# A cross network over gathered embeddings: group 1's pair products on one engine, a padded first select, four warm-up products, later pairs for group 2

## The chip, the cores and the metric

The kernel runs on one core of one Trainium2 chip. Its time is device microseconds of one execution. The engines are TensorE (PE, matrix products; its weight loads stand apart as PEld), VectorE (DVE), ScalarE (ACT), GpSimd (POOL) and SyncE (SP), whose queue issues most of the transfers (DMA).

## The reference, cut to what matters

512 samples look up one row of 16 numbers in each of 39 tables. The rows are crossed three times with the original rows x0: layer l forms all products of a row of x0 and a row of the layer before, and mixes them with a weight matrix; each layer's result is summed over the 16 positions. The sums and a dense input go through a small network.

```python
e = jnp.stack([tbl_f[ids[:, f]] for f in range(39)], axis=1)       # 512 x 39 x 16
xk = e
for W in (f0, f1, f2):                                             # (39*39, 128), (128*39, 128) twice
    z = jnp.einsum('bfd,bgd->bfgd', e, xk).reshape(b, f * g, d)
    xk = jnp.einsum('bpd,pm->bmd', z, W); outs.append(xk)
z = jnp.sum(jnp.concatenate(outs, axis=1), axis=-1)                # 512 x 384
h = jnp.maximum(jnp.concatenate([z, dense_ctx], axis=1) @ W_top1 + b_top1, 0.0)
h = jnp.maximum(h @ W_top2 + b_top2, 0.0)
y = h @ W_top3
```

## The kernel before, in words

**Tiling.** The samples go in 16 groups of 32; a group is four tiles of 8 samples, so there are 64 tiles (T = 0 to 63). One tile fills 128 positions (8 samples by 16).

**Layer 1 of a group.** Since the first crossing is symmetric, it needs only pairs of rows at a distance of 0 to 19. They are laid out as seven products k = 0 to 6 over up to 117 partitions (three distances of 39 rows; 78 in k = 6). For each k the rows, shifted by k, lie in `pairs`; `factor` holds the other side; one elementwise product overwrites `pairs`, and a matrix product with `w1` adds it up in the bank `l1bank` (`layer1`, line 463). Each matrix product shows as two records in the profile, because the data are fp32. ScalarE then rounds the result to `x1h` and VectorE takes the rest, `x1l` (subtraction, line 867) and the sum over positions. The rows come to their places over a chain of transfers on SP's queue (`spread` and `to_pairs`): the gathered rows to a bounce buffer, to `x0per`, four copies to `x0t`, three to `factor`, seven to `pairs`, each step waiting for the one before.

**Who forms the pair products.** From group 1 on, VectorE forms k = 0, 1, 3 (`VPAIRS`, line 861) and GpSimd k = 2, 4, 5, 6 (`PPAIRS`, line 356). The tables `VPAIRS_IN`, `PPAIRS_IN` and `LAYER1_IN` say in which tile VectorE, GpSimd and TensorE do which k of which group. Group 1: VectorE all three in tile 2, GpSimd all four in tile 1 behind that tile's gathers, TensorE k = 0, 1 in tile 2 and the other five in tile 3.

**Group 0** starts before any of that chain. It is split into two units of 16 samples. Unit 0 (`unit0`, line 426) gets its shifted rows from TensorE: products of 0/1 matrices `shift_factor` and `shift` with the 39 rows of `x0per` (the selects, lines 432 and 435), which VectorE multiplies straight from the banks (`unit0_pairs`). Unit 1 uses the chain of transfers; its seven products are VectorE's in tile 1 (line 833), its layer 1 is at line 459.

**One tile on TensorE.** The second crossing is ten groups of features q = 0 to 9 (`tile`, line 491). Each is three products into one of five banks: x1h by w2h, x1h by w2l, x1l by w2h (lines 511 to 513). Behind q = 8 comes the slot: the layer-1 products due in this tile, transposes of the next group's x0 (line 416), part of the top network and the product `gbank` for the third crossing of the tile before (line 487). q = 9 follows. A bank is free again when ScalarE (q = 0, 2, 3, 5, 6, 8; line 701) or VectorE (q = 1, 4, 7, 9; line 907) has scaled it.

**One tile on VectorE** is eight steps, in which it scales its banks and adds ScalarE's products; extra work is put in before a step:

```python
STEPS = [("scale", [1, 0]), ("scale", [4]), ("add", [2, 3]), ("add", [5]), ("scale", [7]),
         ("add", [6]), ("scale", [9]), ("add", [8])]
SIDE_BEFORE = 6
```

GpSimd then folds the tile's two sums (lines 364 to 371) and goes on with gathers and its pair products, all in one program order: `fold(T)`, then gathers and products of tile T.

**Weights of layer 2.** They arrive in three pieces; ScalarE rounds a piece to `w2h` (`w2_high`, line 647), VectorE forms `w2l` (`w2_low`, line 810). In tile 0 TensorE waits for piece 1 ahead of q = 3 and for piece 2 ahead of q = 6. ScalarE asks for the last two pieces after the rows of unit 0 are in `x0per`.

**The start of TensorE.** Before `unit0` it runs six products of no use (`keep_busy(6)`, line 599; twelve records).

Of the kernel before, what the change touches and what calls it, by code (L numbers as in the profile page):

```python
# [5 lines left out]
B, F0, D, M = 512, 39, 16, 128  # L6
# [7 lines left out]
GB = 32  # L14
# [45 lines left out]

UNIT1_IN, UNIT1_BEFORE = 1, 3

LAYER1_IN = {2: (1, [0, 1]), 3: (1, [2, 3, 4, 5, 6])}
VPAIRS_IN = {2: (1, VPAIRS)}
PPAIRS_IN = {1: (1, PPAIRS)}
for group in range(2, NGROUPS):
    T0 = GT * (group - 1)
    if group < 4:
        LAYER1_IN.update({T0: (group, [0, 1]), T0 + 1: (group, [2, 3]), T0 + 2: (group, [4, 5, 6])})  # L70
        VPAIRS_IN.update({T0 - 1: (group, [0, 1]), T0: (group, [3])})
        PPAIRS_IN.update({T0 - 1: (group, [2]), T0: (group, [4, 5, 6])})
        continue
    LAYER1_IN.update({T0 - 1: (group, [0]), T0: (group, [1, 2]), T0 + 1: (group, [3, 4]), T0 + 2: (group, [5, 6])})
    VPAIRS_IN.update({T0 - 2: (group, [0]), T0 - 1: (group, [1]), T0: (group, [3])})
    PPAIRS_IN.update({T0 - 2: (group, [2]), T0 - 1: (group, [4]), T0: (group, [5, 6])})
LAST_L1 = {T: group for T, (group, ks) in LAYER1_IN.items() if ks[-1] == NK - 1}
X0P_IN = {2: 1}
X0P_IN.update({GT * (group - 1) + 1: group for group in range(2, NGROUPS)})
GATHERS_FIRST = (2, range(0, 3))  # L80
GATHERS_IN = {0: (2, range(3, 7)), 1: (2, range(7, FPL)), 2: (3, range(0, 5)), 3: (3, range(5, FPL))}
for group in range(4, NGROUPS):
    for i, ks in enumerate([range(0, 2), range(2, 5), range(5, 7), range(7, FPL)]):
        GATHERS_IN[GT * (group - 3) + i] = (group, ks)
# [33 lines left out]
def build(nc, t):  # L118
# [3 lines left out]
    with ctx:  # L122
        def sb(name, shape, dt=fp32):
            return ctx.enter_context(nc.sbuf_tensor(name, shape, dt))

        def sem(name):
            return ctx.enter_context(nc.semaphore(name))
# [4 lines left out]
        row_ids = sb("row_ids", [128, (NGROUPS - 1) * FPL], i32)  # L132
        rows = sb("rows", [128, 2, FPL, D])
        unit_rows = sb("unit_rows", [128, UNIT_GATHERS, D])
        x0per = sb("x0per", [F0, 2, GB, D])
        factor = sb("factor", [SPT * F0, 2, 512])
        pairs = sb("pairs", [SPT * F0, 2, NK, 512])
        x0pos = sb("x0pos", [128, 2, GT, FP])
# [26 lines left out]
        h2 = sb("h2", [128, 2, CH])  # L165
        y = sb("y", [1, B])
        ident = sb("ident", [128, 128])
        shift = sb("shift", [F0, PER])
        shift_factor = sb("shift_factor", [F0, SPT * F0])
        rowmask = sb("rowmask", [128, TB])  # L170

        ybank = [ctx.enter_context(nc.psum_tensor(f"ybank{i}", [128, 512], fp32)) for i in range(RING)]
# [7 lines left out]
        unit_rows_in = [sem(f"unit_rows_in{u}") for u in range(NU)]  # L180
        unit_bounced = [sem(f"unit_bounced{u}") for u in range(NU)]
        unit_in = [sem(f"unit_in{u}") for u in range(NU)]
        shift_step, shifted_full, factor_ready = sem("shift_step"), sem("shifted_full"), sem("factor_ready")
        rows_in = [sem("rows_in0"), sem("rows_in1")]
        bounced = [sem("bounced0"), sem("bounced1")]
        x0_in = [sem("x0_in0"), sem("x0_in1")]
# [41 lines left out]

        def multiplied(group, k):

            if group == 0:
                return vpairs_ready, NK + k + 1
            if k in VPAIRS:
                return vpairs_ready, NU * NK + (group - 1) * len(VPAIRS) + VPAIRS.index(k) + 1
            return ppairs_ready, (group - 1) * len(PPAIRS) + PPAIRS.index(k) + 1

        def gram_rows(c):

# [4 lines left out]
        def _(sp):  # L243
# [4 lines left out]
            def spread_unit(u):  # L248
                first, n, lanes, gathers = UNITS[u]
                at = sum(g for *_, g in UNITS[:u])  # L250
                sp.wait_ge(unit_rows_in[u], 16 * gathers)
                sp.dma_start(t["unit_bounce"][u], unit_rows[0:n * lanes, at:at + gathers, :].rearrange("p f d -> p (f d)")
                             ).then_inc(unit_bounced[u], 16)
                sp.wait_ge(unit_bounced[u], 16)
                sp.dma_start(x0per[0:F0, 0, first:first + n, :],
                             t["unit_bounce"][u].rearrange("(b l) (f d) -> b (l f) d", l=lanes, d=D)[:, 0:F0, :]
                             .rearrange("b f d -> f b d")).then_inc(unit_in[u], 16)
                if u == 1:
                    sp.wait_ge(unit_in[u], 16)
                    to_pairs(0, first, n)  # L260
# [68 lines left out]
        def _(pool):  # L329
# [66 lines left out]
            gather(*GATHERS_FIRST)  # L396
            for T in range(NCH * TPC - 1):
                fold(T)
                if T in PPAIRS_IN and T >= GT:
                    multiply_pairs(*PPAIRS_IN[T])  # L400
                if T in GATHERS_IN:
                    gather(*GATHERS_IN[T])
                if T in PPAIRS_IN and T < GT:
                    multiply_pairs(*PPAIRS_IN[T])

        @block.tensor
        def _(pe):
# [18 lines left out]
            def unit0():  # L426

                n = UNITS[0][1] * D
                x0 = x0per[0:F0, 0, 0:n // D, :].rearrange("p b d -> p (b d)")  # L430
                pe.wait_ge(unit_in[0], 16)
                nc.tensor.matmul(ybank[-1][0:SPT * F0, 0:n], shift_factor[:], x0, start=True, stop=True
                                 ).then_inc(shifted_full, 1)
                for k in range(NK):
                    nc.tensor.matmul(ybank[k // 2][0:SPT * F0, k % 2 * n:(k % 2 + 1) * n],
                                     shift[:, k:k + SPT * F0], x0, start=True, stop=True).then_inc(shifted_full, 1)
                x0_transposed(0, range(0, n // 128)).then_inc(x0p_full, 1)
                for k in range(NK):
                    m = PAIR_ROWS[k]
                    pe.wait_ge(vpairs_ready, k + 1)  # L440
                    last = nc.tensor.matmul(l1bank[:, 0:n], w1[0:m, k, :], pairs[0:m, 0, k, 0:n],  # L441
                                            start=(k == 0), stop=(k == NK - 1))
                last.then_inc(l1_full, 1)
# [153 lines left out]
            def keep_busy(matmuls):  # L597
                for _ in range(matmuls):
                    nc.tensor.matmul(gbank[:], w1[:, 0, :], w1[:, 0:4, :].rearrange("p k m -> p (k m)"),  # L599
                                     start=True, stop=True)  # L600
# [1 line left out]
            pe.wait_ge(const_step, CONSTS)  # L602
            pe.wait_ge(shift_step, 7)
            pe.wait_ge(w1_step, 2)
            keep_busy(6)
            unit0()

            def finish(c):
# [177 lines left out]
        @block.vector  # L786
        def _(dve):
            dve.sem_inc(acc_step, NSTEPS)
            nc.vector.memset(x0diag[:, 1, :, :, :], 0.0).then_inc(diag_zero, 1)
            nc.vector.memset(w1t[0:F0, 0, :], 0.0).then_inc(w1_step, 1)  # L790

            dve.wait_ge(const_step, CONSTS)
            for start in range(0, PER, F0):
                n = min(F0, PER - start)
                nc.vector.tensor_copy(shift[:, start:start + n], ident[0:F0, 0:n]).then_inc(shift_step, 1)
            dve.wait_ge(shift_step, 4)
            for j, start in enumerate(FACTOR_START):
                nc.vector.tensor_copy(shift_factor[:, j * F0:(j + 1) * F0], shift[:, start:start + F0]
# [75 lines left out]
            def tile(T):  # L874
# [15 lines left out]
                for n, (kind, used) in enumerate(STEPS):  # L890
                    if T == UNIT1_IN and n == UNIT1_BEFORE:
                        unit1_pairs()
                    if T == UNIT1_IN and n == SIDE_BEFORE:
                        unit_layer1(1)
                    if n == SIDE_BEFORE and T in VPAIRS_IN:
                        multiply_pairs(*VPAIRS_IN[T])
                    if n == SIDE_BEFORE and T in LAST_L1 and i == GT - 1:
                        layer1(LAST_L1[T])
                    if step_before(n):
                        dve.wait_ge(acc_step, done + step_before(n))  # L900
                    if kind == "scale":
                        q = used[0]
                        start = product(used[1]) if len(used) > 1 else scaled[:, slot, :]
                        dve.wait_ge(y_ready, T * NQ + (q + 1))
                        for j, f in enumerate(GROUPS[q]):
                            cols = slice(j * M, (j + 1) * M)
                            last = nc.vector.scalar_tensor_tensor(  # L907
                                out=scaled[:, slot, cols], in0=ybank[q % RING][:, cols],
                                scalar=x0pos[:, p, i, f:f + 1],
                                in1=start[:, cols], op0=ALU.mult, op1=ALU.add)  # L910
                    else:
                        terms = [product(q) for q in used]
                        last = nc.vector.tensor_tensor(  # L913
                            added[:, slot, :], terms[0], terms[1] if len(terms) > 1 else added[:, slot, :], ALU.add)
                    last.then_inc(acc_step, 1)
# [15 lines left out]

            w2_low(0)
            unit0_pairs()
            w2_low(1)
            unit_layer1(0)
            w2_low(2)
            diagonal(0)
            for T in range(NCH * TPC):
                if T == UNITS[1][0] // TB:
                    diagonal(1)  # L940
                tile(T)
                if T in LAST_L1 and T % GT < GT - 1:
                    layer1(LAST_L1[T])
# [67 lines left out]
```

## Time and profile before

| | |
|---|---|
| runs | 668.85, 669.56, 675.18 us; median 669.56 us |
| profiled execution | 673.81 us, of it 672.0 us span from the first to the last instruction |
| busy | PE 648.4 us (96%), DVE 523.7 (78%), ACT 490.3 (73%), POOL 434.3 (65%) |
| chain that ended last | PE 93%, DVE 3%, ACT 2%, DMA 1% |
| mean granted TensorE clock | 0.990 of 2.4 GHz |

All times of single events are microseconds from the start of the span. Neighbouring instructions of one engine overlap in the records by some 0.08 us, so a run of instructions is best measured from start to start. A granted clock of 1.00 is 2.4 GHz, 0.50 is 1.2 GHz.

### The profile page before, as it was taken

To read this page: it belongs to the slowest core of one execution; us is meant where nothing else is said; L and a number is where in the kernel's file an instruction comes from. 1 tells how busy PE (TensorE), PEld (TensorE's weight loads), DVE (VectorE), ACT (ScalarE), POOL (GpSimd) and SP (SyncE) were. 2 spreads that over 40 slices of the span, in tenths; PEclk is the share of its full clock that TensorE was granted. 3 is DMA by queue.
4 is the path that set the end of the run, shared out by engine and by line. 5 is a ranking of instruction groups with operands and counts; after the bars stand their busy time and mean duration, and the time that the engine had idled before them with its cause. 6 is when DMAs were issued, how large, how long until landed. Compare 5 with 4: busy or idle time off the path is not lost.

```text
span 672.0 us, 10949 instructions
## 1 busy us (share of the span) xinstructions
PE 648.4 (96%) x2900; PEld 497.3 (74%) x2900; DVE 523.7 (78%) x1327; ACT 490.3 (73%) x1677; POOL 434.3 (65%) x420
## 2 busy tenths in 40 slices
PE   4995999999999999999999999999999999999997
PEld 1673677777777778778777877777777787777876
DVE  3696789897886888887897888878796887887770
ACT  1582778787886777777887768778787777878871
POOL 7775796978876676765778676667768662442210
PEclk9896999999999999999999999999999999999999
DMA  4643229241414050230404123040411303000000
GB/s 116 151 131 100 73 62 284 63 119 21 124 14 132 3 139 5 46 99 13 133 2 121 24 58 88 13 133 3 112 34 34 111 14 129 1 6 1 2 0 1
DMA packets 64908, 45.64 MB, mean 68 GB/s; under 512 B 36437, under 2 KB 47647, under 8 KB 64846
## 3 DMA queue, kind: packets, MB, share of 16 engines
q1 hardware_dynamic: 54335, 40.25, 21.6%
q0 software_dynamic: 5120, 1.32, 2.0%
q10 hardware_dynamic: 5391, 3.37, 1.8%
q8 instruction: 23, 0.38, 0.2%
q14 instruction: 39, 0.32, 0.1%
HBM read 38.47 MB, written 5.22 MB: 65 GB/s over the span
## 4 chain that ended last, share of the span: by engine, by line
PE 93%; DVE 3%; ACT 2%; DMA 1%; issue 1%; ACTq 0%; DVEq 0%
PE ybank L511 21%; PE ybank L513 21%; PE ybank L512 21%; PE l1bank L470 13%; PE gbank L487 6%; PE aux L559 5%; PE gbank L599 1%; ACT prod L701 1%; PE aux L586 1%; DVE pairs L861 1%; PE gbank L416 1%; PE l1bank L441 1%; DVE scaled L907 1%; DMA prod<-in_w1b 1%; DVE added L913 0%
## 5 line engine op out<-in xcount | busy, mean ns | idle before, releaser
L701 ACT ACTIVATE prod<-ybank,x0pos 128x128 f32<-128x128 f32 x1536 | 416.6, 384 | 67.9 <-PE ybank L513 41.4
L511 PE MATMUL ybank<-w2h,x1h 128*128 128x512 f32 (+1 forms) x640 | 262.9, 411 | 1.8 <-DVE x1l L840 1.1
L907 DVE SCALAR_TENSOR_TENSOR scaled<-ybank,x0pos,scaled 128x128 f32<-128x128 f32 x704 | 199.1, 343 | 81.5 <-PE ybank L513 80.9
L513 PE MATMUL ybank<-w2h,x1l 128*128 128x512 f32 (+1 forms) x640 | 247.2, 386 | 0.0
L512 PE MATMUL ybank<-w2l,x1h 128*128 128x512 f32 (+1 forms) x640 | 246.8, 386 | 0.0
L345 POOL DMA_INDIRECT rows<-in_table,row_ids x150 | 171.6, 1144 | 38.8 <-issue 33.4
L364 POOL TENSOR_TENSOR both<-scaled,added 128x512 f32<-128x512 f32 x63 | 82.2, 1304 | 159.2 <-DVE added L913 158.9
L913 DVE TENSOR_TENSOR added<-prod,added 128x512 f32<-128x512 f32 x192 | 142.8, 744 | 7.1 <-ACT prod L701 5.8
L511 PEld LDWEIGHTS ybank<-w2h,x1h 128*128 128x128 f32 x640 | 120.6, 189 | 31.8 <-DVE scaled L907 4.0
L512 PEld LDWEIGHTS ybank<-w2l,x1h 128*128 128x128 f32 x640 | 120.6, 188 | 25.6 <-issue 0.2
L513 PEld LDWEIGHTS ybank<-w2h,x1l 128*128 128x128 f32 x640 | 120.4, 188 | 23.3
L470 PE MATMUL l1bank<-pairs,w 117*128 117x512 f32 (+1 forms) x210 | 100.6, 597 | 6.9 <-DVE pairs L861 6.9
L356 POOL TENSOR_TENSOR pairs<-pairs,factor 117x512 f32<-117x512 f32 (+1 forms) x60 | 87.8, 1476 | 0.0
L907 DVE SCALAR_TENSOR_TENSOR scaled<-ybank,x0pos,prod 128x128 f32<-128x128 f32 x256 | 71.9, 343 | 20.1 <-ACT prod L701 12.3
L686 ACT COPY gram<-gbank 128x320 f32<-128x320 f32 x64 | 47.4, 740 | 26.5 <-PE gbank L487 26.5
L470 PEld LDWEIGHTS l1bank<-pairs,w 117*128 117x128 f32 (+1 forms) x210 | 39.7, 190 | 35.6 <-issue 25.9
L913 DVE TENSOR_TENSOR added<-prod 128x512 f32<-128x512 f32 x64 | 64.9, 1014 | 0.3 <-issue 0.3
L366 POOL TENSOR_TENSOR both<-both 128x256 f32<-128x256 f32 x63 | 47.5, 753 | 4.9
L559 PEld LDWEIGHTS aux<-gram,w 128*128 128x128 f32 x312 | 38.7, 192 | 12.8 <-issue 11.5
L487 PE MATMUL gbank<-x0diag,x 128*128 128x320 f32 x128 | 47.7, 454 | 0.5 <-DVE x L929 0.5
L559 PE MATMUL aux<-gram,w 128*128 128x128 f32 x312 | 39.0, 275 | 0.8 <-ACT gram L686 0.8
L371 POOL TENSOR_TENSOR x<-both 128x128 f32<-128x128 f32 x63 | 34.7, 551 | 4.9
(76 smaller groups left out, 244.6 us busy)
## 6 DMA issues: line engine op xcount, KB each, us to landing
pairs<-x0t SPq DMA_DIRECT2D x90, 234.0 KB
x0t<-x0per SPq DMA_DIRECT2D x45, 78.0 KB
factor<-x0t SPq DMA_DIRECT2D x45, 78.0 KB
gram<-in_f ACTq DMA_DIRECT2D x3, 832.0 KB, 7.2
rows<-in_table,row_ids POOLq DMA_INDIRECT x150
pairs<-x0t SPq DMA_DIRECT2D x15, 156.0 KB
x0diag<-x0pos SPq DMA_DIRECT2D x120, 10.0 KB
bounce<-rows SPq DMA_DIRECT2D x15, 80.0 KB, 1.6
```

Of the source, the lines that this page charges most:

```text
L345: nc.gpsimd.indirect_dma_start(rows[:, p, k, :], None, t["table"], bass.IndirectOffsetOnAxis(ap=row_ids[:, at:at + 1].bitcast(u32), axis=0 ...
L356: nc.gpsimd.tensor_tensor(pairs[0:n, p, k, :], pairs[0:n, p, k, :], factor[0:n, p, :], ALU.mult).then_inc(ppairs_ready, 1)
L364: nc.gpsimd.tensor_tensor(both[:], scaled[:, slot, :], added[:, slot, :], ALU.add).then_inc(joined, 1)
L470: last = nc.tensor.matmul(l1bank[:], w1[0:n, k, :], pairs[0:n, p, k, :], start=(k == 0), stop=(k == NK - 1))
L487: nc.tensor.matmul(gbank[:, 0:TB * FP], x2[:, i, :], x0diag[:, group % 2, i, :, :].rearrange("p r f -> p (r f)"), start=True, stop=True).t ...
L511: nc.tensor.matmul(out, x1h[:, p, pos], high, start=True, stop=False)
L512: nc.tensor.matmul(out, x1h[:, p, pos], low, start=False, stop=False)
L513: nc.tensor.matmul(out, x1l[:, p, pos], high, start=False, stop=True).then_inc(y_ready, 1)
L559: last = nc.tensor.matmul(out, w3[:, f, :], right, start=(f == 0), stop=(f == F0 - 1))
L701: done = nc.scalar.activation(prod[:, n % PRODS, j * M:(j + 1) * M], ybank[q % RING][:, j * M:(j + 1) * M], ACT.Copy, scale=x0pos[:, p, i, ...
L907: last = nc.vector.scalar_tensor_tensor(out=scaled[:, slot, cols], in0=ybank[q % RING][:, cols], scalar=x0pos[:, p, i, f:f + 1], in1=start ...
L913: last = nc.vector.tensor_tensor(added[:, slot, :], terms[0], terms[1] if len(terms) > 1 else added[:, slot, :], ALU.add)
```

## The change

- Group 1's seven pair products are all VectorE's: k = 0, 1, 2 in tile 2 ahead of step 4, k = 3 in tile 2 ahead of step 6, k = 4, 5, 6 in tile 3 ahead of step 3. TensorE takes k = 0, 1, 2 in tile 2 and 3 to 6 in tile 3. GpSimd forms none of them.
- Group 2's pair products come one tile later on both engines (VectorE k = 0, 1 in tile 4 and 3 in tile 5; GpSimd k = 2 in tile 4 and 4, 5, 6 in tile 5, now always ahead of the tile's gathers), and its layer 1 moves from tiles 4, 5, 6 (2, 2 and 3 products) to tiles 5 and 6 (3 and 4).
- Group 2's gathers stand as 4, 4 and 2 instead of 3, 4 and 3 (before tile 0's fold, behind it, behind tile 1's).
- `x0per`, `shift` and `shift_factor` have 128 partitions instead of 39. VectorE clears the part of `x0per` that unit 0 uses first thing (the transfer into it waits for that), and the selects of unit 0 read all 128 rows. The transposes still read 39.
- `keep_busy(6)` ahead of unit 0 becomes `keep_busy(4)`.
- On VectorE unit 0's `x1l` comes ahead of piece 1 of `w2l`, and the first `diagonal` moves from ahead of tile 0 to ahead of tile 1.

```diff
+PAIRS1_BEFORE = {(2, 4): [0, 1, 2], (2, 6): [3], (3, 3): [4, 5, 6]}
-LAYER1_IN = {2: (1, [0, 1]), 3: (1, [2, 3, 4, 5, 6])}
-VPAIRS_IN = {2: (1, VPAIRS)}
-PPAIRS_IN = {1: (1, PPAIRS)}
+LAYER1_IN = {2: (1, [0, 1, 2]), 3: (1, [3, 4, 5, 6])}
+VPAIRS_IN = {}
+PPAIRS_IN = {}
...
+    if group == 2:
+        LAYER1_IN.update({T0 + 1: (group, [0, 1, 2]), T0 + 2: (group, [3, 4, 5, 6])})
+        VPAIRS_IN.update({T0: (group, [0, 1]), T0 + 1: (group, [3])})
+        PPAIRS_IN.update({T0: (group, [2]), T0 + 1: (group, [4, 5, 6])})
+        continue
...
-GATHERS_FIRST = (2, range(0, 3))
+GATHERS_FIRST = (2, range(0, 4))
...
-        x0per = sb("x0per", [F0, 2, GB, D])
+        x0per = sb("x0per", [128, 2, GB, D])
...
+                if u == 0:
+                    sp.wait_ge(x0per_zero, 1)
...
-                x0 = x0per[0:F0, 0, 0:n // D, :].rearrange("p b d -> p (b d)")
+                x0 = x0per[:, 0, 0:n // D, :].rearrange("p b d -> p (b d)")
...
-            keep_busy(6)
+            keep_busy(4)
...
+            nc.vector.memset(x0per[:, 0, 0:UNITS[0][1], :], 0.0).then_inc(x0per_zero, 1)
...
+                    if (T, n) in PAIRS1_BEFORE:
+                        multiply_pairs(1, PAIRS1_BEFORE[T, n])
...
             w2_low(0)
             unit0_pairs()
+            unit_layer1(0)
             w2_low(1)
-            unit_layer1(0)
             w2_low(2)
-            diagonal(0)
             for T in range(NCH * TPC):
+                if T == 1:
+                    diagonal(0)
```

## Rows read from the trace of the kernel before

**Rows 1.** Waits of PE, 0 to 110 us: who waited, for whom; total, times, longest
```profile
PE l1bank L470 <- DVE pairs L861: 6.9, 2, 4.5
```
**Rows 2.** Waits of PE, 77 to 640 us, the whole answer
```profile
PE ybank L511 <- DVE x1l L867: 0.3, 1, 0.3
```
**Rows 3.** Timeline of DVE and POOL, 54 to 60 us: start, duration, engine, line, operation
```profile
54.03 5.79 DVE L861 TENSOR_TENSOR pairs<-pairs,factor 117x512 f32<-117x512 f32 x1
...
54.35 4.92 POOL L356 TENSOR_TENSOR pairs<-pairs,factor 117x512 f32<-117x512 f32 x4
```
**Rows 4.** Line 861 over the whole span: ns min/median/max, first and last start
```profile
L861 DVE TENSOR_TENSOR pairs<-pairs,factor x45: 677/683/5786, 53.4 to 586.6; 117x512 f32<-117x512 f32 x45
```
**Rows 5.** Windows, PE alone: length, busy (records), granted clock, DMA share, GB/s
```profile
17.40:21.00 3.60, 3.60 (x18) 1.00 1.16 311
21.50:24.50 3.00, 3.00 (x9) 0.50 0.62 138
...
59.50:66.00 6.50, 6.12 (x15) 0.52 0.35 96
```
**Rows 6.** Chain that ended last, 8 to 30 us: start, length, engine, tile, line
```profile
9.44 7.92 PE gbank L599 x12
...
26.05 0.38 ACT x1h L666
...
26.45 0.43 DVE x1l L840
```
**Rows 7.** Timeline of PEld, weight loads of the fillers at the higher pace
```profile
15.06 0.19 PEld L599 LDWEIGHTS gbank<-w 117*128 117x128 f32 x1 [0.24 <-issue]
...
16.35 0.19 PEld L599 LDWEIGHTS gbank<-w 117*128 117x128 f32 x1 [0.24 <-issue]
```
**Rows 8.** Timeline of ACT and its queue, 15 to 23 us
```profile
15.09 1.29 ACTq L638 DMA_DIRECT2D gram<-in_f  x2
...
21.26 1.58 ACT L647 CAST w2h<-gram 128x1664 fp32r<-128x1664 f32 x1
```
**Rows 9.** Timeline of PE: selects, unit 0's layer 1, unit 1's layer 1
```profile
17.82 3.18 PE L435 MATMUL ybank<-x0per,shift 39*117 39x256 f32 x14
...
21.03 4.98 PE L441 MATMUL l1bank<-pairs,w 117*128 117x256 f32 x14
...
41.02 3.19 PE L459 MATMUL l1bank<-pairs,w 117*128 117x256 f32 x14
```
**Rows 10.** Timeline of DVE, 8 to 45 us, in brackets idle before and releaser
```profile
8.16 1.14 DVE L806 TENSOR_TENSOR w<-w,prod 117x896 f32<-117x896 f32 x1 [4.45 <-DMA prod<-in_w1b]
...
27.94 1.89 DVE L810 TENSOR_TENSOR w2l<-gram,w2h 128x1664 fp32r<-128x1664 f32 x1 [0.72 <-ACT w2h L647]
...
38.58 1.13 DVE L907 SCALAR_TENSOR_TENSOR scaled<-ybank,x0pos,scaled 128x128 f32<-128x128 f32 x4 [0.27 <-PE ybank L513]
```
**Rows 11.** Chain that ended last, 45 to 97 us, tiles 2 to 6
```profile
45.44 0.51 PE ybank L511
...
51.80 0.41 DVE scaled L907 x2
...
75.81 0.60 ACT x1h L682
...
77.18 0.50 PE ybank L511
...
83.60 1.72 PE l1bank L470 x4
...
94.24 0.37 PE gbank L416 x4
...
95.87 0.23 PE ybank L511
```
**Rows 12.** Timeline of SP's queue: group 1's seven pair transfers
```profile
44.88 2.89 SPq L275 DMA_DIRECT2D pairs<-x0t  x7
```
**Rows 13.** Timeline of POOL: group 2's k = 4, 5, 6
```profile
93.32 4.22 POOL L356 TENSOR_TENSOR pairs<-pairs,factor 117x512 f32<-117x512 f32 x3
```

More of the change, by code:

```diff
@@ L61 @@
 UNIT1_IN, UNIT1_BEFORE = 1, 3
-LAYER1_IN = {2: (1, [0, 1]), 3: (1, [2, 3, 4, 5, 6])}
-VPAIRS_IN = {2: (1, VPAIRS)}
-PPAIRS_IN = {1: (1, PPAIRS)}
+UNIT_GROUPS = 2
+PAIRS1_BEFORE = {(2, 4): [0, 1, 2], (2, 6): [3], (3, 3): [4, 5, 6]}
+LAYER1_IN = {2: (1, [0, 1, 2]), 3: (1, [3, 4, 5, 6])}
+VPAIRS_IN = {}
+PPAIRS_IN = {}
 for group in range(2, NGROUPS):
     T0 = GT * (group - 1)
-    if group < 4:
+    if group == 2:
[3 more added lines that the diff above has]
+        continue
+    if group == 3:
         LAYER1_IN.update({T0: (group, [0, 1]), T0 + 1: (group, [2, 3]), T0 + 2: (group, [4, 5, 6])})
@@ L79 @@
 X0P_IN.update({GT * (group - 1) + 1: group for group in range(2, NGROUPS)})
-GATHERS_FIRST = (2, range(0, 3))
-GATHERS_IN = {0: (2, range(3, 7)), 1: (2, range(7, FPL)), 2: (3, range(0, 5)), 3: (3, range(5, FPL))}
+GATHERS_FIRST = (2, range(0, 4))
+GATHERS_IN = {0: (2, range(4, 8)), 1: (2, range(8, FPL)), 2: (3, range(0, 5)), 3: (3, range(5, FPL))}
 for group in range(4, NGROUPS):
@@ L167, in build @@
         ident = sb("ident", [128, 128])
-        shift = sb("shift", [F0, PER])
-        shift_factor = sb("shift_factor", [F0, SPT * F0])
+        shift = sb("shift", [128, PER])
+        shift_factor = sb("shift_factor", [128, SPT * F0])
         rowmask = sb("rowmask", [128, TB])
@@ L182, in build @@
         unit_in = [sem(f"unit_in{u}") for u in range(NU)]
-        shift_step, shifted_full, factor_ready = sem("shift_step"), sem("shifted_full"), sem("factor_ready")
+        x0per_zero, shift_step, shifted_full, factor_ready = sem("x0per_zero"), sem("shift_step"), sem("shifted_full"), sem("factor_ready")
         rows_in = [sem("rows_in0"), sem("rows_in1")]
@@ L229, in multiplied @@
         def multiplied(group, k):
-            if group == 0:
-                return vpairs_ready, NK + k + 1
+            if group < UNIT_GROUPS:
+                return vpairs_ready, (group + 1) * NK + k + 1
             if k in VPAIRS:
-                return vpairs_ready, NU * NK + (group - 1) * len(VPAIRS) + VPAIRS.index(k) + 1
-            return ppairs_ready, (group - 1) * len(PPAIRS) + PPAIRS.index(k) + 1
+                return vpairs_ready, (UNIT_GROUPS + 1) * NK + (group - 2) * len(VPAIRS) + VPAIRS.index(k) + 1
+            return ppairs_ready, (group - 2) * len(PPAIRS) + PPAIRS.index(k) + 1
         def gram_rows(c):
@@ L398, in _ @@
                 fold(T)
-                if T in PPAIRS_IN and T >= GT:
+                if T in PPAIRS_IN:
                     multiply_pairs(*PPAIRS_IN[T])
@@ L402, in _ @@
                     gather(*GATHERS_IN[T])
-                if T in PPAIRS_IN and T < GT:
-                    multiply_pairs(*PPAIRS_IN[T])
         @block.tensor
@@ L794, in _ @@
                 n = min(F0, PER - start)
-                nc.vector.tensor_copy(shift[:, start:start + n], ident[0:F0, 0:n]).then_inc(shift_step, 1)
+                nc.vector.tensor_copy(shift[:, start:start + n], ident[:, 0:n]).then_inc(shift_step, 1)
             dve.wait_ge(shift_step, 4)
```

## The prediction

> **What bounds the kernel now.** The page's chain of waits is nearly all TensorE, so the first question is where that engine idles. Read its waits in two stretches. From 77 us to 640 us the whole list is one wait of 0.3 us [rows 2]: there time is only removed by removing TensorE work, and the change removes none. What it can win lies before 77 us, and whatever is won there is carried to the end undiminished, as long as no new wait arises.
>
> In the first 110 us the wait for VectorE's pair products stands out, 6.9 us in two times [rows 1]. The timeline shows why: VectorE's product k = 1 of group 1 starts at 54.03 and takes 5.79 us, while GpSimd runs its four products of that group from 54.35 for 4.92 us [rows 3]. The median of this line is 683 ns and only this one is long [rows 4]: VectorE was kept out of the operands until GpSimd's last product was done. Then read the clock by windows: from 59.5 to 66 us TensorE is at it nearly all the time with 0.52 granted, the 1.2 GHz level [rows 5]; before that it had been mostly idle. The stall is paid twice.
>
> There is a second drop. From 17.4 to 21.0 TensorE is busy without a gap at 1.00, with the selects over 39 rows; from 21.5 to 24.5 it runs at 0.50 [rows 5]. Fourteen records of 256 columns took 3.18 us for the selects (39 rows) and 3.19 us for unit 1's layer 1 (117 rows): rows cost no time. Unit 0's layer 1, the same fourteen, took 4.98 us [rows 9].
>
> **The change, part by part.**
>
> *Fillers.* They run from 9.44 for 7.92 us, to 17.36 [rows 6]. ScalarE asks for the last weight pieces at 15.09, which it does behind the arrival of unit 0's rows [rows 8], so 2.27 us of them are run for nothing. At the end their weight loads stand (16.35 - 15.06)/3 = 0.43 us apart, one a record [rows 7]; four records less are 1.72 us, and the selects start at 15.64, still behind the arrival. Bounds: 0 (if the clock rises so late that the rows are there long after) and 2.27. I take **-1.72**.
>
 Bounds 0 and -1.79. The clearing of `x0per` is on VectorE ahead of a 4.45 us idle [rows 10], and the transfer that waits for it is issued only after the gathers: nothing. Without that cover it would cost at most what it takes, and the 39 against 128 rows in VectorE's small copies none.
>
> *ScalarE in between.* Its rounding of weight piece 1 began at 21.26 and took 1.58 us [rows 8], with no idle before it, so the piece had landed by then, when exactly is not shown. Unit 0's layer 1 now ends some 3.5 us earlier, at 22.5; if the rounding still starts at 21.26 it holds `x1h` to 22.84. Bounds 0 and 0.35; **+0.2**.
>
> *x1l ahead of w2l, diagonal later.* VectorE's work between unit 0's `x1l` (26.45 [rows 6]) and unit 1's, which releases TensorE at 45.44 [rows 11], grows by one `w2_low`, 1.89 us, some 1.8 from start to start. It fills the 0.72 us idle before the piece at 27.94 and the 0.27 before the bank at 38.58 [rows 10], with some 0.15 of overlap; the diagonal stays inside the stretch. VectorE has hardly other idle there, so this comes out as **+0.65** at tile 2; bounds 0.3 and 1.1. TensorE's q = 3 of tile 0 meets piece 1 about on time: both come some 2.5 us behind the start of `x1l`.
>
> *Group 1's pairs.* Tile 2 starts at 45.44 and tile 4 at 77.18: 31.74 us [rows 11]. The new two tiles from rows of tiles 4 and 5. Nine groups from 77.18 to 83.60 are 6.42 us, or 6.15 in a tile that does not begin with a wait; two layer-1 products are 1.72, so 0.86 each; transposes, `gbank` and q = 9 are 95.87 - 94.24 = 1.63 [rows 11]. VectorE reaches the place ahead of step 4 at 51.80 [rows 11]; its products cost 0.60 each from start to start, so k = 0 is ready at 52.4, and TensorE, done with q = 8 at 51.86, waits 0.65; k = 1 and 2 keep ahead of it. Tile 2: 6.42 + 0.65 + 2.58 + 1.63 = 11.28. Tile 3: 6.15 + four products 3.44, then the same tail that leads from 75.8 to 77.18 over `x1h` and `x1l`, 1.39 = 10.98; VectorE has three products more but waited 3 us for that tail before. Sum 22.3, so **-9.5**; it holds both the stall and the low clock. Bounds: the pair transfers are issued from 44.88 for 2.89 us [rows 12], and VectorE now asks for k = 0 about 3 us earlier, near 48.8. No row shows their landing. If it waits, step 4 and the banks behind it wait too; 2 us of that at most, since even at 53.4 there was no wait.
>
> *Group 2 and the queues.* GpSimd does one gather more ahead of tile 0's fold; that fold is next wanted by the `gbank` product behind unit 1's 3.19 us layer 1 [rows 9], so it is hidden, and without that cover it would cost one gather. Group 2's gathers end earlier, hence SP's bounce too; behind those nothing is delayed. What loses slack are group 2's own products: k = 4, 5, 6 took 4.22 us [rows 13] and were due a tile later, now they are due in the very next slot. There they began at 93.32, 6.9 us after TensorE's tile 5 (86.38: 83.60 + 1.72 + 1.06 for `gbank` and q = 9), with one product of 1.3 us ahead of the fold that will not stand there; so 5.6 us into tile 6 at most, and k = 6 is ready at 9.8. TensorE's slot comes at 6.15 and wants k = 6 at 8.7: a wait of up to 1.1, less if the fold comes sooner. **+0.5**; bounds 0 and 3.4 (rival D).
>
> **Sum**: -1.72 - 1.79 + 0.2 + 0.65 - 9.5 + 0.5 = -11.7 from the profiled execution's 673.81 us (span 672.0): **662.1 us**. That execution stands 4.25 us above the median of 669.56; the runs go from 668.85 to 675.18, and a lockout of VectorE that comes out shorter in some executions would do that. Since the change takes the stall away whatever its length, I hold to 662.1, which is 1.1% under the median.
>
> **The rivals.**
>
> *B. The clock still drops after the selects.* The 128 rows then win nothing and the 1.79 us stay: 663.9. For it: no row shows a 128-row product of zeros keeping the clock. Against: the change from 39 to 117 rows was followed by the rise [rows 5, 9]. The Trainium skill speaks for this rival: "TensorE: Matmul & The Clock Gate", section "What's actually happening", lets the clock follow how busy the engine has been and says nothing of rows. By that alone filling rows changes nothing, though it would not have lowered the clock after a stretch with no gap either; the trace disagrees with it there.
>
> *C. The 4.25 us are not the lockout* but something that this execution alone had; all steps hold and the result lies that much lower, 657.9. Against: they fit the stall well.
>
> *D. The lockout moves to group 2.* GpSimd's three products now end just before the slot, beside VectorE's two-operand additions of tile 6. If those are shut out for all 4.22 us [rows 13], as k = 1 was for four products [rows 3], VectorE loses some 3.4 us beyond its idle, and layer 1 does not cover it: 665.5. Against: these three ran beside such additions before without a TensorE wait. The Trainium skill, "SBUF — State Buffer", section "Who interferes with whom", has the loser blocked for one instruction of the other engine; rows 3 show four. By the page the price of D would be about one product and the time 663.
>
> *E. The clock does not rise in time.* The paces say that it rose near 14.5, 5 us after the fillers' start; the four now end at 15.64. In an execution where the rise comes behind that point and the padded selects don't count, selects take 3.18 longer, layer 1 loses the 1.79 and 1.4 more (6.38 at half clock against 4.98), and six groups of tile 0 at double 0.68 cost 4.1: 662.1 + 10.5 = 672.6, slower than before. For it: only 1.1 us are in hand. Against: layer 1's 117 rows brought the clock back within it [rows 5].
>
> **How the numbers follow.** Forecast 0.55, B 0.16, C 0.14, D 0.10, E 0.05. The range 657.0 to 666.5 takes in the forecast with its bounds, B, C and D; E and what I have not thought of stay out. 1% is about what a measurement of this kernel can tell from no change; the border for faster is 662.86. Of the forecast's 0.55 some 0.43 lie under it, all of C, 0.05 of B and D: 0.62. Slower by over 1% (676.3) is the end of E and the unforeseen, 0.04; the rest, 0.34, is within.
>
> **What would show it.** Fillers: the selects start near 15.6. Rows: 1.00 granted from 19 to 23 us and layer 1 of unit 0 in 3.2. Order: `x1h` near 22.6, tile 2 starting near 42.8. Pairs: seven products of 0.68 us, a TensorE wait of 0.7 in tile 2 and no low clock after it, tile 4 near 65. Group 2: at most 0.5 us of waiting in tiles 5 and 6. I am wrong if VectorE waits for transfers in tile 2, if the window behind the selects shows 0.50, or if TensorE waits between 65 and 100 us.

## The result and the profile after

| | before | after |
|---|---|---|
| median | 673.69 us (20 runs, 668.57 to 675.18) | 667.03 us (20 runs, 664.78 to 669.02) |
| profiled execution | 673.81 us, span 672.0 | 667.09 us, span 665.4 |
| ratio of the compared runs | | 0.992, 95% interval 0.9901 to 0.9938 |

The change makes the kernel faster, by 0.8% in the ratio of the compared runs (0.6 to 1.0%). The forecast was 662.1 us with a range up to 666.5; the gain is a little over half of the one that was worked out, and 667.03 lies just above the range. With 20 runs the median of before is not the 669.56 us of its first three, but that of the profiled execution: seven runs lie at 668.6 to 670.0, thirteen at 673.3 to 675.2. Of the 20 runs of the changed kernel thirteen have a mean granted clock of 1.000 or 0.999, the profiled one among them, and seven one of 0.997, with a median 1.2 us above that of the thirteen: in those seven the clock fell somewhere, and no profile of them shows where.

Where the 6.7 us come from is read from when TensorE starts a tile, the first record of q = 0 in the timeline (before: 45.44 and 77.18 in [rows 11]):

| start of tile | before | after | after less before |
|---|---|---|---|
| 0 | 26.93 | 24.14 | -2.79 |
| 2 | 45.44 | 45.05 | -0.38 |
| 4 | 77.18 | 67.69 | -9.49 |
| 7 | 105.51 | 98.74 | -6.77 |
| 63 | 641.69 | 635.02 | -6.67 |

The start wins 2.8 us and tiles 0 and 1 give 2.4 of them back; tiles 2 and 3 win 9.1; tiles 4 to 6 give 2.7 back; from tile 7 to the end nothing moves. The waits of TensorE in the first 110 us of the changed kernel, to be set against [rows 1] (lines of the changed kernel are 8 to 12 higher: 478 is layer 1, 467 that of unit 1, 366 and 871 the pair products on GpSimd and VectorE, 843 those of unit 1):

```profile
PE l1bank L478 <- POOL pairs L366: 1.7, 2, 1.5
PE l1bank L467 <- DVE pairs L843: 1.5, 1, 1.5
PE ybank L519 <- DVE x1l L850: 1.2, 2, 0.9
PE l1bank L478 <- DVE pairs L871: 0.8, 1, 0.8
```

The 6.9 us of before are 0.8; what [rows 3] showed is gone, and so is the low clock behind it [rows 5]. The windows of TensorE (length, busy, granted clock, DMA share, GB/s):

```profile
16.30:19.80 3.50, 3.50 (x18) 1.00 1.01 241
19.90:23.20 3.30, 3.30 (x16) 1.00 1.14 267
54.00:60.00 6.00, 6.00 (x28) 1.00 0.28 53
60.00:66.00 6.00, 6.00 (x21) 1.00 0.51 148
```

In their place stand two waits that before did not have: 1.5 us for unit 1's products in tile 1, 1.7 for GpSimd's products in tiles 5 and 6. The first, in the timelines of VectorE and of GpSimd, 36 to 43 us (start, duration; line 925 is the addition, 374 to 381 are the fold of tile 0), VectorE first:

```profile
36.43 1.12 DVE L919 SCALAR_TENSOR_TENSOR scaled<-ybank,x0pos,scaled 128x128 f32<-128x128 f32 x4
37.47 1.83 DVE L925 TENSOR_TENSOR added<-prod 128x512 f32<-128x512 f32 x1
39.23 3.20 DVE L843 TENSOR_TENSOR pairs<-pairs,factor 117x256 f32<-117x256 f32 x7
```

and GpSimd in the same stretch:

```profile
36.48 0.94 POOL L355 DMA_INDIRECT rows<-in_table,row_ids  x1 [0.30 <-issue]
37.43 1.31 POOL L374 TENSOR_TENSOR both<-scaled,added 128x512 f32<-128x512 f32 x1
38.82 1.06 POOL L376 TENSOR_TENSOR both<-both 128x256 f32<-128x256 f32 x1
39.96 0.52 POOL L381 TENSOR_TENSOR x<-both 128x128 f32<-128x128 f32 x1
```

VectorE is done with tile 0 at 34.5, but GpSimd is still in its gathers until 37.42, one more than before. So the fold starts just as VectorE comes to an addition of two operands, which takes 1.83 us (0.84 in the kernel before, 0.68 undisturbed), and goes on beside unit 1's seven products, 3.20 us instead of 2.42. In the kernel before the fold ran from 37.27 to 39.9, nearly all of it beside VectorE's scalings, which kept their 1.12 us, four at a time. The second loss, in the timeline of GpSimd, 75 to 97 us:

```profile
75.25 2.54 POOL L355 DMA_INDIRECT rows<-in_table,row_ids  x1 [0.31 <-issue]
...
80.42 1.30 POOL L374 TENSOR_TENSOR both<-scaled,added 128x512 f32<-128x512 f32 x1
...
83.69 1.26 POOL L366 TENSOR_TENSOR pairs<-pairs,factor 117x512 f32<-117x512 f32 x1
...
92.03 4.64 POOL L366 TENSOR_TENSOR pairs<-pairs,factor 117x512 f32<-117x512 f32 x3
```

and in that of TensorE, its layer-1 products of tile 5:

```profile
81.61 1.88 PE L478 MATMUL l1bank<-pairs,w 117*128 117x512 f32 x4
85.01 1.12 PE L478 MATMUL l1bank<-pairs,w 117*128 117x512 f32 x2 [1.52 <-POOL pairs L366]
```

Tile 3's gathers end only at 80.4, tile 4's fold behind them at 83.7, k = 2 at 84.96; TensorE had wanted it at 83.5 and waited 1.52 us.

### The profile page after: what moved, and what is told of

It is laid out like the page before. It is cut to its first block, busy times and chain, and to the rows that moved or that the text cites. A ratio compares the mean times of both kernels' runs of the same rounds, so it can differ in the third digit from the quotient of the medians.

```text
span 665.4 us, 10944 instructions
## 1 busy us (share of the span) xinstructions
PE 644.2 (97%) x2896; PEld 493.7 (74%) x2896; DVE 522.2 (78%) x1332; ACT 489.2 (74%) x1677; POOL 435.5 (65%) x416
## 4 chain that ended last, share of the span: by engine, by line
PE 89%; DVE 3%; POOL 3%; ACT 2%; issue 1%; DMA 1%; ACTq 0%; DVEq 0%; POOLq 0%
PE ybank L519 20%; PE ybank L521 20%; PE ybank L520 19%; PE l1bank L478 13%; PE gbank L495 5%; PE aux L567 5%; DVE scaled L919 1%; ACT prod L709 1%; PE aux L594 1%; POOL rows L355 1%; PE gbank L607 1%; PE gbank L424 1%; POOL pairs L366 1%; DMA prod<-in_w1b 1%; DVE added L925 1%
## 5 line engine op out<-in xcount | busy, mean ns | idle before, releaser
L919 DVE SCALAR_TENSOR_TENSOR scaled<-ybank,x0pos,scaled 128x128 f32<-128x128 f32 x704 | 199.2, 344 | 80.4 <-PE ybank L521 79.8
L355 POOL DMA_INDIRECT rows<-in_table,row_ids x150 | 177.6, 1184 | 38.8 <-issue 34.1
L366 POOL TENSOR_TENSOR pairs<-pairs,factor 117x512 f32<-117x512 f32 (+1 forms) x56 | 82.6, 1486 | 0.0
L925 DVE TENSOR_TENSOR added<-prod 128x512 f32<-128x512 f32 x64 | 67.0, 1046 | 0.0
```

The source lines that it names most:

```text
L355: nc.gpsimd.indirect_dma_start(rows[:, p, k, :], None, t["table"], bass.IndirectOffsetOnAxis(ap=row_ids[:, at:at + 1].bitcast(u32), axis=0 ...
L366: nc.gpsimd.tensor_tensor(pairs[0:n, p, k, :], pairs[0:n, p, k, :], factor[0:n, p, :], ALU.mult).then_inc(ppairs_ready, 1)
L919: last = nc.vector.scalar_tensor_tensor(out=scaled[:, slot, cols], in0=ybank[q % RING][:, cols], scalar=x0pos[:, p, i, f:f + 1], in1=start ...
L925: last = nc.vector.tensor_tensor(added[:, slot, :], terms[0], terms[1] if len(terms) > 1 else added[:, slot, :], ALU.add)
```

## The experiments

All times are medians of runs. Each changed kernel was timed beside the kernel before on the same chip. The changed kernel itself had 667.03 us once and 666.21 another time, and the medians of before went from 670.09 to 673.97, as its two groups of runs came in different shares; so the ratio to before and the distances between tile starts in the profile carry the verdicts. Theory throughout: the lost 5 us are operands shut out in tile 1 and GpSimd late in tiles 5 and 6.

**Tile 1: the gathers ahead of the fold.** Two kernels, the changed one with fewer of group 2's gathers ahead of tile 0's fold:

```diff
-GATHERS_FIRST = (2, range(0, 4))
-GATHERS_IN = {0: (2, range(4, 8)), 1: (2, range(8, FPL)), ...
+GATHERS_FIRST = (2, range(0, 3))                                      # 3, 4, 3
+GATHERS_IN = {0: (2, range(3, 7)), 1: (2, range(7, FPL)), ...
+GATHERS_FIRST = (2, range(0, 2))                                      # 2, 4, 4, the other kernel
+GATHERS_IN = {0: (2, range(2, 6)), 1: (2, range(6, FPL)), ...
```

> The changed kernel with group 2's gathers at 3, 4, 3 again. Theory (operands shut out): the extra gather holds tile 0's fold on GpSimd until 37.43 us, where it meets VectorE's two-operand additions and unit 1's pair products; without it the fold starts near 36.2, meets less of them, and TensorE's wait for unit 1's products falls from 1.5 us to 0.5 or less; tile 2 starts 1 to 2 us sooner, total about 665.5. Rival (order on VectorE): the time goes because piece 1 of w2l now stands behind x1l; then tile 2 starts at 45.0 as with the change and the total stays at 667.0.

> The changed kernel with group 2's gathers at 2, 4, 4: two fewer ahead of tile 0's fold. Theory (operands shut out): the fold begins right behind VectorE's tile 0, near 34.6, and is over before the addition at 37.5; addition 0.7 us instead of 1.83, seven products 2.4 instead of 3.2, tile 2 starts near 43.0, total about 665.0. Rival (order on VectorE): no change, 667.0.

Measured: 3, 4, 3: 666.21 us, ratio 0.9899 (0.9864 to 0.9934); 2, 4, 4: 665.65 us, 0.9914 (0.9878 to 0.9951). The intervals do not tell them from the changed kernel's 0.992, but the profiles do. From tile 0 to tile 2 are 20.9 us with the change, 19.8 with 3, 4, 3 and 19.2 with 2, 4, 4. TensorE's wait for unit 1's products is 1.5, 0.4 and none. The timeline of VectorE with 2, 4, 4:

```profile
36.79 0.94 DVE L925 TENSOR_TENSOR added<-prod 128x512 f32<-128x512 f32 x1
37.65 2.42 DVE L843 TENSOR_TENSOR pairs<-pairs,factor 117x256 f32<-117x256 f32 x7
```

and of GpSimd, the fold of tile 0:

```profile
33.95 1.87 POOL L374 TENSOR_TENSOR both<-scaled,added 128x512 f32<-128x512 f32 x1 [0.52 <-DVE added L925]
35.90 0.74 POOL L376 TENSOR_TENSOR both<-both 128x256 f32<-128x256 f32 x1
36.72 0.46 POOL L381 TENSOR_TENSOR x<-both 128x128 f32<-128x128 f32 x1
```

The fold now waits for VectorE and not for gathers, and is over when the products begin: 2.42 us. The order of VectorE is the same in all three kernels, so the rival cause falls. The extra gather itself is worth 1.1 us (20.9 to 19.8); the 0.6 that are left with 3, 4, 3 need another cause, which is taken up below.

**Tile 5: group 2's layer 1.** The changed kernel with another split over tiles 5 and 6:

```diff
-        LAYER1_IN.update({T0 + 1: (group, [0, 1, 2]), T0 + 2: (group, [3, 4, 5, 6])})
+        LAYER1_IN.update({T0 + 1: (group, [0, 1]), T0 + 2: (group, [2, 3, 4, 5, 6])})
```

> The changed kernel with group 2's layer 1 split as k = 0, 1 in tile 5 and 2 to 6 in tile 6. Theory (GpSimd late): the wait of 1.5 us for k = 2 in tile 5 goes, tile 6 covers it; tile 7 starts some 1.5 to 2.2 us sooner, total about 665.2. Rival (GpSimd is the bound of tiles 5 and 6 whatever the split): TensorE waits the same time in tile 6 instead, total 667.0.

Measured: 665.22 us, ratio 0.9913 (0.9882 to 0.9943). From tile 4 to tile 7 are 29.7 us instead of 31.0 (before: 28.3 with the same seven products); the wait for GpSimd falls from 1.7 to 0.3 us, and the longest of tile 3's gathers took the same in both profiles (2.54 and 2.53 us). It is the split that held TensorE, not GpSimd whatever the split.

**Both mends.**

> The changed kernel with both mends together: gathers 2, 4, 4 and group 2's layer 1 as 2 and 5 products. If the two losses are separate, as told by theory (operands shut out in tile 1, GpSimd late in tile 5), their gains add: about 1.7 + 1.3 us, 664.0. Rival: group 2's gathers, now later by two, make GpSimd later again in tile 5, and only one of the gains is kept: 665.3.

> Both mends once more on the same chip as the changed kernel: 662.9, some 4 us less than the changed kernel beside it.

> The changed kernel as it is, on the same chip as the others of this call, to set them against: 667.0.

Measured: 662.94 us, ratio 0.9842 (0.982 to 0.9865). Again on another chip, 663.52 us beside 666.21 us (665.53 to 666.92) of the changed kernel: 2.7 us less than it, where 4 were expected, its ten runs there being 0.8 us faster than the twenty above. In both profiles tile 0 to 2 takes 19.2 us and tile 4 to 7 28.8; GpSimd no longer stands among the waits of TensorE, which in the first of them are (besides the start):

```profile
PE ybank L519 <- DVE x1l L850: 1.1, 2, 0.9
PE l1bank L478 <- DVE pairs L871: 0.8, 1, 0.8
PE ybank L519 <- DVE scaled L919: 0.4, 1, 0.4
PE ybank L519 <- DVE x1l L877: 0.3, 1, 0.3
```

Both gains are kept. From tile 4 to 7 there is 0.9 us more than the split alone gave, and that is not the work of a mend: one of tile 3's gathers, the third, took 2.53 or 2.54 us in nine of the twelve profiles of the changed kernel and its variants, and 1.33 or 1.34 in three, both of these among them. With both mends and VectorE's old order (below) it took 2.54 us, and tile 4 to 7 took 29.7 us as with the split alone. The changed kernel with nothing but 39 rows undone (below) is the third with the short gather, and has 29.9 us from tile 4 to 7 instead of 31.0; its timeline of GpSimd, to be set against the gather at 75.25 above:

```profile
75.05 1.33 POOL L355 DMA_INDIRECT rows<-in_table,row_ids  x1 [0.30 <-issue]
```

So that gather's length alone is worth about 1 us, and why it differs stays open. The version with both mends beats both kernels. That its profiled execution took 662.19 us, the time forecast for the change, confirms nothing: two mends were needed for it.

**Group 1's pairs alone**, on the kernel before (`PAIRS1_BEFORE`, the entries of group 1 in the three tables and the counts of the change; nothing else):

> The kernel before with group 1's pair products all on VectorE as in the change, and nothing else of it. Theory: from tile 2's to tile 4's start 22.6 us instead of 31.7; but group 2's products k = 0, 1, still asked for in tile 3, now come some 3 us before their transfers have landed, VectorE waits for them ahead of group 1's x1l, and only about 6 of the 9 us are kept: 667.5 against an execution of before at 674. Rival (the landing is early enough): all 9 us, 664.5.

Measured: 666.70 us, ratio 0.9941 (0.9913 to 0.9969). The lockout is gone. VectorE waits 1.3 us for the transfer of group 2's k = 0, and TensorE 2.1 us for the x1l behind it, as the theory had it; its waits of TensorE begin with this one:

```profile
PE ybank L513 <- DVE x1l L869: 2.1, 1, 2.1
```

Here the profiled execution has both tiles in 24.4 us (before 31.7, the change 22.6). Behind the wait the clock falls, and tile 4 takes 10.6 us instead of the 9.0 of before; the window of TensorE:

```profile
71.00:75.00 4.00, 3.99 (x11) 0.57 0.69 188
```

From tile 2 to tile 7 this kernel takes 54.3 us in its profile, the change 53.7, before 60.1. So asking later for group 2's pairs saves the wait and the drop of the clock behind it, and, as the change does it, loses most of that again in tiles 4 to 6. By the medians this one part (666.70 us, 0.9941) is not told from the whole change (667.03 us, 0.992): the other parts together bring no more than some tenths of a per cent.

**GpSimd's products apart**, on the kernel before:

```diff
-PPAIRS_IN = {1: (1, PPAIRS)}
+PPAIRS_FIRST = {1: (1, [2, 4])}                 # ahead of tile 1's gathers
+PPAIRS_IN = {1: (1, [5, 6])}                    # behind them
```

> The kernel before with GpSimd's four products of group 1 in two pairs, k = 2, 4 ahead of tile 1's gathers and 5, 6 behind them; VectorE still forms 0, 1, 3 in tile 2. Theory (VectorE is shut out by products that run back to back): VectorE's product k = 1 falls between them or beside one pair, 0.7 to 3.2 us instead of 5.8, TensorE's wait in tile 2 falls from 6.9 to 3 us or less; total 667 or less. Rival (k = 1 waits for something else, its transfer): 5.8 us and the total of before.

Measured: 670.80 us, ratio 0.9961 (0.994 to 0.9983). VectorE's three products take 1.88 us together in its timeline:

```profile
54.83 1.88 DVE L864 TENSOR_TENSOR pairs<-pairs,factor 117x512 f32<-117x512 f32 x3
```

k = 1 had waited for GpSimd and not for a transfer: the products now run beside gathers (54.51 to 58.78). But TensorE still waits 3.2 us. Of the 6.9 us of [rows 1] only the second wait was the lockout; the first is for k = 0, which VectorE forms only ahead of step 6. In the kernel before, the timeline of TensorE:

```profile
54.26 1.10 PE L470 MATMUL l1bank<-pairs,w 117*128 117x512 f32 x2 [2.41 <-DVE pairs L861]
59.88 2.08 PE L470 MATMUL l1bank<-pairs,w 117*128 117x512 f32 x2 [4.52 <-DVE pairs L861]
```

That first wait stays, and the first two of GpSimd's products add 0.8 us to it, since they now delay an addition of VectorE in front (1.49 us, from 51.75, instead of 0.69). The clock still falls behind the wait (0.50 granted from 55.5 to 62), and tile 2 to 4 takes 29.5 us: without the lockout, but with the products in their old place, only 2.2 of the 9.1 us are won, and the total falls short of the 667 expected.

**The kernel before, three more profiles**, to see an execution of its lower cluster:

> The kernel before once more, for a second profile of it. Theory (the lockout has two lengths): an execution near 674 shows VectorE's product k = 1 at 5.8 us, one near 669.5 shows it at 2 to 3 us, since VectorE gets in behind the first of GpSimd's four products. Rival (the spread is the clock): k = 1 is at 5.8 us in both and the difference of some 4.5 us lies in stretches at 0.50.

> As the run before, once more, so that both lengths may be seen: theory 2 to 3 us for k = 1 near 669.5 and 5.8 us near 674; rival 5.8 us in both.

> The kernel before once more, for a profile of an execution near 669.5. Theory: k = 1 at 2 to 3 us there. Rival: 5.8 us there too, and the spread of before lies elsewhere.

Measured: 674.81, 675.69 and, timed, 674.48 us. In each profile the three products took 6.99 us, as in the first; none of the profiled executions was one near 669.5. What is different there stays open.

**The start of TensorE**: six fillers again; 39 rows again; both.

```diff
-            keep_busy(4)
+            keep_busy(6)                                                          # fillers
-                x0 = x0per[:, 0, 0:n // D, :].rearrange("p b d -> p (b d)")
+                x0 = x0per[0:F0, 0, 0:n // D, :].rearrange("p b d -> p (b d)")    # rows; shift and shift_factor alike
```

> The changed kernel with six fillers again. Theory (the fillers only delay the selects): the two more end 0.9 to 1.7 us later, by the pace at which they run, and the whole is that much longer, about 668.2. Rival (the fillers buy the clock): with four the clock is lower through later work in some executions, with six it is not, and the total is 667.0 or less.

> The changed kernel with the selects reading 39 rows again (the clearing of the rest stays). Theory (rows count for the clock): 0.50 granted behind the selects, unit 0's layer 1 near 5 us instead of 3.23, total about 668.7. Rival (the clock follows busy time alone, as the Trainium skill's page on the clock gate has it): layer 1 stays at 3.23 and the total at 667.0.

> The changed kernel with both edits at TensorE's start undone: six fillers and selects over 39 rows. Theory (either edit alone keeps the clock up, only both undone let it fall): 0.50 granted behind the selects and layer 1 of unit 0 at 4 to 5 us in most executions, total about 668.8. Rival (the start's clock does not hang on either edit): layer 1 at 3.3 us in most, total within 0.7 of the changed kernel's.

Measured: 666.76, 666.69 and 668.34 us. Each edit undone alone costs nothing that these runs can tell (no run of the changed kernel stood beside these two), against both theories: with six fillers the selects start 2.7 us later in the profile (18.8 against 16.1, 1.1 of it a later arrival of the weights), but tile 2 only 1.04 later, since a later tile 0 escapes the collision (19.2 us from tile 0 to 2); with 39 rows the clock stayed up in the profile, layer 1 at 3.29 us. With both undone it falls, 668.34 us against the changed kernel's 666.21 on the same chip; the windows of TensorE in that kernel, selects and layer 1:

```profile
19.00:22.30 3.30, 3.30 (x18) 1.00 1.11 303
22.50:25.50 3.00, 3.00 (x8) 0.51 0.47 105
```

Of its ten runs seven have a mean granted clock of 0.997 or less, with six fillers alone one of ten, with 39 rows alone three of ten, and of the changed kernel's runs none of the ten beside it and seven of the twenty above. So the clock falls less often where one edit is left in, and no gain of the second shows. But that is no rule. The kernel with GpSimd's products apart has six fillers and 39 rows too, and in its profile the clock held; its layer 1 of unit 0 in TensorE's timeline:

```profile
23.30 3.29 PE L444 MATMUL l1bank<-pairs,w 117*128 117x256 f32 x14
```

What decides whether the clock falls behind the selects is not shown.

**VectorE's old order at the start** (piece 1 of `w2l` ahead of `x1l`, diagonal ahead of tile 0), on the changed kernel and on both mends:

> The changed kernel with VectorE's old order at the start (piece 1 of w2l ahead of unit 0's x1l, diagonal ahead of tile 0). Theory (the order gives little): tile 0 starts about 1 us later, tile 2 within 0.5 us of the changed kernel's, since VectorE has the same work between; total 667.0, within 0.7. Rival (the order is what lost tile 2): tile 2 starts 1 us or more sooner, total 666.0.

> Both mends (gathers 2, 4, 4; group 2's layer 1 as 2 and 5) with VectorE's old order at the start. Theory (x1l ahead is worth something once nothing else holds tile 1): 0.5 to 1 us longer than both mends with the new order, 663.6. Rival (the order is worth nothing): 662.9.

Measured: 666.00 us, ratio 0.9881 (0.9852 to 0.9911), tile 2 starting at 46.2, not sooner; and with both mends 662.99 us beside 663.52 with the new order. The profiled execution of the first, 668.66 us, is the longest of its four runs: the fold of tile 0, from 39.20 on, met unit 1's products there, which took 4.58 us instead of 2.42, so the collision is there in the old order too. And with four fillers and 128 rows the clock fell all the same, not behind the selects but in tile 0:

```profile
24.80:28.10 3.30, 3.17 (x8) 0.50 0.18 21
```

The new order did not cause the loss in tile 1, and is worth nothing that can be measured. With both mends the old order takes 18.5 us from tile 0 to tile 2 and the new 19.2: it only moves piece 1 behind the start of tile 0.

## Why the prediction was wrong, point by point

Predicted against the profiled execution of before, measured from the tile starts:

| step | predicted | measured |
|---|---|---|
| start to tile 0: fillers, rows, ScalarE | -1.72 - 1.79 + 0.2 = -3.3 | -2.8 |
| VectorE's order, tile 0 to tile 2 | +0.65 | +2.4 |
| group 1's pairs, tile 2 to tile 4 | -9.5 | -9.1 |
| group 2 and the queues, tile 4 to tile 7 | +0.5 | +2.7 |
| the rest | 0 | +0.1 |
| sum | -11.7 | -6.7 |

*Group 1's pairs* was right in mechanism and size: the wait of 0.65 us in tile 2 came as 0.8, VectorE's products took 0.63 each, no transfer was waited for, and the low clock went with the stall. That GpSimd's products held VectorE is shown by the two kernels on before. One reading has to be set right: the 6.9 us were told as the lockout's, and 2.4 of them were the wait for k = 0. The sum did not suffer, since it was built from the new places of the products, step 4 among them, but how much of the gain is the earlier place's and how much the other engine's is not shown: no run moved the place alone.

*The step that failed most plainly* is the sentence on the extra gather: "that fold is next wanted by the `gbank` product ..., so it is hidden, and without that cover it would cost one gather". The reader of the fold's result was looked up, and it did not wait. What was not looked up is what runs on VectorE at the fold's new time. The collision that [rows 3] showed for the pair products was known, and here a fold and an addition met in the same way: against before it cost 1.0 us on the addition and 0.8 on the products, on the engine that TensorE then waits for in tile 1. So a term put at 0 came to 1.7 us. The kernels with fewer gathers ahead give it back: with 2, 4, 4 there are 19.2 us between the tiles, which is 0.7 over before, where +0.65 had been said for the order alone. Putting back the one gather (3, 4, 3) gives only 1.1 of the 1.7. The rest goes with another thing that the sum left out: tile 0 now starts sooner, so VectorE comes sooner to the steps that a fold behind its gathers collides with. With six fillers the gathers stand as 4, 4, 2 too, but tile 0 starts at 26.85, the fold (37.35) waits for VectorE and not for gathers, and the way takes 19.2 us. In the second profile of the changed kernel tile 0 starts at 23.02, 1.1 us sooner than in the first, the fold only at 37.87; unit 1's products take 4.96 us, and tile 2 starts only 0.5 sooner (44.53). So part of what the start wins is given back in tile 1.

*Group 2's products* were said to lose slack, with +0.5 and the bound of 3.4, and that step failed by size: 2.7. The working had only tile 6 as the narrow place, a "wait of up to 1.1". It was tile 5: the five gathers of tile 3 took 7.9 us (72.48 to 80.40), one of them 2.54, so tile 4's fold began only when TensorE was 5.4 us into tile 5, and k = 2 came 1.5 us late. Where that one gather took 1.33 us instead, the wait for GpSimd was 0.6 us in all and the loss 1.6 (29.9 against 28.3), so some 1.1 of the 2.7 hang on one gather's length. Moving the layer-1 products out of tile 4 had made that tile shorter, 7.3 us, less than GpSimd needs for five gathers and a fold. What was counted is the products' new slot, not the work of GpSimd ahead of them against the shortened tile.

*The start* came 0.5 us short because the four fillers ran nearly all at the low pace, 6.67 us for eight records, and the selects began at 16.13 and not at 15.64. Layer 1 fell from 4.98 to 3.29 us [rows 9]; that the 128 rows are needed for it is not so, since it took 3.29 us over 39 rows too. The Trainium skill's "TensorE: Matmul & The Clock Gate", section "What's actually happening", has the clock follow how busy the engine has been recently. That fits the profile with four fillers and 39 rows, where the clock stayed up, and not the one with six and 39, where TensorE was as busy and the clock fell. No run here says why.

*The rivals.* B did not come in any profile of the changed kernel; where the clock fell in its runs at 0.997 is not shown. C is refuted in that the 4.25 us are nothing that one execution alone had: thirteen of 20 runs of before lie there. What they are stays open. That the lockout is shorter in the faster runs, as the sum assumed, is not shown either, since none of them was profiled. D named the right engine pair and the wrong place: in tile 6 the three products of GpSimd, 4.64 us, made VectorE's additions 1.51 and 1.64 us without a TensorE wait for them; the shutting-out that cost time was tile 1's fold. There the addition waited for one instruction of GpSimd, as the Trainium skill's "SBUF — State Buffer", section "Who interferes with whom", has it: it went on to 39.30, and the fold's first instruction ended at 38.74. The 5.79 us of before, over four instructions, do not agree with that. E was not seen: in every profile of the changed kernel and its variants the fourteen records of the selects took 3.18 or 3.19 us.

## What to carry to other kernels

When an instruction on GpSimd moves by a microsecond, look at what VectorE does at the new time, and not only at who reads its result. Here an addition of two operands beside a fold took 1.83 us instead of 0.84, and a move that was free by its dependences cost 1.1 us. When work leaves a tile, that tile gets shorter for every other engine too; work that was just hidden there, here GpSimd's gathers, comes out at the far end. Undo the parts of a bundled change one by one, and in pairs as well: two edits that may serve the same end can each look useless when undone alone. Take one part alone on the kernel before, too: here the medians do not tell one of them from the whole change.

## What the runs showed that was not expected

- TensorE's fillers run at half pace from their first record on, 0.83 us a record in the changed kernel, in windows whose granted clock reads 1.00: the row does not show the low level ahead of the first rise. Eight records took from 5.31 to 6.67 us in the profiles of the changed kernel alone, so the moment of the rise is not fixed.
- The weights that the fillers wait for arrive at different times: the fillers' start lies between 9.3 and 11.3 us over the profiles, more than most edits at the start can bring.
- VectorE was shut out by four instructions of GpSimd running back to back, 5.79 us (5.78 in the others), in all four profiles of the kernel before. Where two of them ran back to back, in the kernel with GpSimd's products apart, an addition of VectorE took 1.49 us instead of 0.69, about one instruction's wait. What lets VectorE in there and not here is not shown.
